# Output projection woven into the attention stage, with three single score banks in the causal layer

## What was changed

`attn_out` is gone; `attend` is now `attend_out`. Of a sequence whose four groups are finished, the sums and values are moved from one SBUF buffer to others. The sums are inverted on 128 partitions, stored, and loaded again repeated over the rows of each head. Then the product with the output weights, the residual, the layer norm, the turning and the router logits follow at fixed places (q, 0 to 15: four groups of four chunks) among the scores of the next sequence, through one spare bank pX. The last sequence is done behind the last group. In layer 0 the column scores have two banks in place of three, and the two matmuls of a pair of column scores stand on either side of a pair of row scores. In layer 1 row and column scores have three single banks each; row scores of the first two chunks share a bank by pairs and one mask matmul covers both, column scores and exponentials of the last two chunks are done by pairs. Layer 1 keeps five groups of loads in place of six. The two loads of expert weights are both issued in the routing stage, where before one of them was issued in `attn_out`.

```diff
+    NB = 5 if causal else 6
     NPAIR = KC * G // 2
-    NST = KC * G
     LOADS = 9
     QK, QKM = 3 * HD, 3 * HD + 2
     MAXPOS = 2
     STEP = QK if causal else P // 2
     SETS = 2 if causal else 1
+    NUSE = 12 if causal else 16
+    NROW = 12 if causal else NPAIR
+    BANKS = 3 if causal else 2
+    USES = 5
...
+        pST = [m.ps(f"pST{u}", [P, T]) for u in range(BANKS)]
+        pS = [m.ps(f"pS{u}", [P, T] if causal else [P, 2 * T]) for u in range(BANKS)]
         pO = m.ps("pO", [P, T])
+        pX = m.ps("pX", [P, T])
...
+            def o_move(i):
+                g, b = i % NG, i // NG
+                half = (g % 2) * (P // 2)
+                if b > 1:
+                    sp.wait_ge(s_oT, (b - 1) * DC)
                 sp.wait_ge(s_o, i + 1)
-                sp.dma_start(o[i], osb[i % NG][:, :]).then_inc(s_os[i % NG], 16)
+                sp.dma_start(sums[b % 2][g * 2 * HD:(g + 1) * 2 * HD, :], osb[g][1:P:2 * HD, :]).then_inc(s_os[g], 16)
+                sp.dma_start(num[b % 2][half:half + P // 2, g // 2, :], osb[g][0:P:2, :]).then_inc(s_os[g], 16)
+            def x_load(b):
+                if b > 0:
+                    sp.wait_ge(s_pr, (b - 1) * USES + 2)
+                sp.dma_start(xin[:, :, :], x[b * T:(b + 1) * T, :].rearrange("(t p) d -> p t d", p=P)).then_inc(s_x, 16)
+            def inverses(b):
+                sp.wait_ge(s_rec, b + 1)
+                sp.dma_start(rd[b].rearrange("h (a t) -> (h a) t", a=8), sums[b % 2][:, :]).then_inc(s_rst, 16)
+                if b > 0:
+                    sp.wait_ge(s_oT, b * DC)
+                sp.wait_ge(s_rst, (b + 1) * 16)
+                for c in range(DC):
+                    sp.dma_start(share[:, c, :], rd[b, c * NH // DC:(c + 1) * NH // DC, :].rearrange("h (a t) -> h a t", a=1)
+                                 .broadcast_to((NH // DC, HD, T))).then_inc(s_rd, 16)
...
             for i in range(GROUPS):
+                b, s = i // NG - 1, i % NG
                 if i + 1 < GROUPS:
                     maxima_in(i + 1)
                 if i > 0:
-                    o_out(i - 1)
+                    o_move(i - 1)
+                if s == 1 and b >= 0:
+                    inverses(b)
                 if i + NB - 1 < GROUPS:
                     if i > 0:
                         sp.wait_ge(s_pv, i * KC)
                     load(i + NB - 1)
-            o_out(GROUPS - 1)
-            for g in range(NG):
-                sp.wait_ge(s_os[g], 16 * B)
+                if b >= 0 and s == 0:
+                    x_load(b)
+                    if b > 0:
+                        xT_store(b - 1)
+                if b >= 0 and s == 3:
+                    x_store(b)
+            o_move(GROUPS - 1)
+            inverses(B - 1)
+            x_load(B - 1)
+            xT_store(B - 2)
...
+            def bank_free(place):
+                i, k = (place - BANKS) // (NROW + 1), (place - BANKS) % (NROW + 1)
+                if i < 0:
+                    return
+                if k == MAXPOS:
                     wait(pe, s_mc, i)
                 else:
-                    wait(pe, s_mx, i * NPAIR + k - (0 if k == MAXPOS else 1))
-                for u in range(2):
-                    if causal:
-                        pe.matmul(out[:, u, c * P:W], ident_b[:, :], rmask[:, :], start=True, stop=False, skip_group_check=True)
-                for u in range(2):
-                    if causal:
-                        last = pe.matmul(out[:, u, 0:W], qs[r][0:2 * QK, 2 * u + p, c * P:(c + 1) * P], ks[r][0:2 * QK, p, 0:W],
-                                         start=False, stop=True, skip_group_check=True)
-                    else:
-                        rows = slice(u * P // 2, u * P // 2 + QK)
-                        last = pe.matmul(out[:, u, :], qs[r][rows, p, c * P:(c + 1) * P], ks[r][rows, p, :], start=True, stop=True)
-                last.then_inc(s_s, 1)
+                    pe.wait_ge(s_mx, min(i * NROW + k + (1 if k < MAXPOS else 0), GROUPS * NROW))
+            def row_mask(i, c, p, u):
+                place = row_place(i, row_use(c, p, u))
+                W = (c + 1) * P
+                bank_free(place)
+                if c < 2:
+                    out = pS[place % BANKS][:, 0:2 * W].rearrange("p (u w) -> p u w", u=2)[:, :, c * P:W]
+                    mask = rmask[:, :].rearrange("p (a w) -> p a w", a=1).broadcast_to((P, 2, P))
+                else:
+                    out, mask = pS[place % BANKS][:, c * P:W], rmask[:, :]
+                pe.matmul(out, ident_b[:, :], mask, start=True, stop=False, skip_group_check=True)
...
+            def row_pair(i, c, p, between=None):
+                if not causal:
+                    bank_free(row_place(i, row_use(c, p, 0)))
+                    row_scores(i, c, p, 1)
+                    row_scores(i, c, p, 0).then_inc(s_s, 1)
+                elif c < 2:
+                    row_mask(i, c, p, 0)
+                    row_scores(i, c, p, 0)
+                    if between:
+                        between()
+                    row_scores(i, c, p, 1).then_inc(s_s, 1)
+                else:
+                    for u in range(2):
+                        row_mask(i, c, p, u)
+                        row_scores(i, c, p, u).then_inc(s_s, 1)
...
+            def col_scores(i, c, p, u):
                 r = i % NB
-                n = i * NST + c * G + 2 * p
+                n = use(i, c, 2 * p + u)
+                both = causal and c >= 2
                 lo = c * P if causal else 0
-                for u in range(2):
-                    wait(pe, s_exp, n + u - 2)
-                    rows = slice(0, 2 * QKM) if causal else slice(u * P // 2, u * P // 2 + QKM)
-                    last = pe.matmul(pST[(n + u) % 3][:, lo:T], ks[r][rows, p, c * P:(c + 1) * P],
-                                     qs[r][rows, 2 * u + p if causal else p, lo:T], start=True, stop=True)
-                last.then_inc(s_st, 1)
+                cols = slice(u * (T - lo), (u + 1) * (T - lo)) if both else slice(lo, T)
+                if u == 0 or not both:
+                    wait(pe, s_exp, n - BANKS + 1)
+                rows = slice(0, 2 * QKM) if causal else slice(u * P // 2, u * P // 2 + QKM)
+                last = pe.matmul(pST[n % BANKS][:, cols], ks[r][rows, p, c * P:(c + 1) * P],
+                                 qs[r][rows, 2 * u + p if causal else p, lo:T], start=True, stop=True)
+                if u == 1 or not both:
+                    last.then_inc(s_st, 1)
...
+            def output(b, h):
+                if h == 0:
+                    pe.wait_ge(s_oT, (b + 1) * DC)
+                if h == 0 or b < B - 1:
+                    wait(pe, s_pr, b * USES + h)
+                for t in range(2):
+                    for c in range(DC):
+                        last = pe.matmul(bank(b, h)[:, t * D:(t + 1) * D], oT[:, c, (2 * h + t) * P:(2 * h + t + 1) * P], wsb[:, c, :],
+                                         start=(c == 0), stop=(c == DC - 1))
+                last.then_inc(s_px, 1)
+            def turn(b, c):
+                if c == 0:
+                    pe.wait_ge(nm.s_xn, b + 1)
+                if b < B - 1:
+                    pe.wait_ge(s_pr, b * USES + 2 + c)
+                for t in range(BT):
+                    last = pe.transpose(bank(b, 2 + c)[:, t * P:(t + 1) * P], nm.xn[0][:, t, c * P:(c + 1) * P], ident[:, :])
+                last.then_inc(s_px, 1)
+            def router(b):
+                pe.wait_ge(s_pr, b * USES + 4)
+                for t in range(BT):
+                    for c in range(DC):
+                        last = pe.matmul(bank(b, 4)[:, t * E:(t + 1) * E], xT[:, c, t * P:(t + 1) * P], gsb[:, c, :],
+                                         start=(c == 0), stop=(c == DC - 1))
+                last.then_inc(s_px, 1)
+            def behind(i, c):
+                b, q = i // NG - 1, i % NG * KC + c
+                if b < 0:
+                    return
+                if q == 7:
+                    output(b, 0)
+                elif q == 9:
+                    output(b, 1)
+                elif q == 13:
+                    turn(b, 0)
+                elif q == 14:
+                    turn(b, 1)
+                elif q == 15:
+                    router(b)
...
+                    for p in range(2):
+                        col_scores(i, c, p, 0)
+                        if causal and c >= 2:
+                            col_scores(i, c, p, 1)
+                        if more:
+                            row_pair(i + 2, c, p, (lambda: col_scores(i, c, p, 1)) if causal and c < 2 else None)
+                        elif causal and c < 2:
+                            col_scores(i, c, p, 1)
+                        if not causal:
+                            col_scores(i, c, p, 1)
+                        if p == 0 and not causal:
+                            if c > 1:
+                                sums_before(i, c - 1)
```

(264 more changed lines are left out.)

583 lines of the change are left out of this document (191 added, 392 removed).

## What the kernel has to compute

```python
# layer 0 (positions rotated, softmax over ALL keys, then the lower triangle is kept)
attn = softmax(einsum('bhqd,bhkd->bhqk', q, k) / 4) * tril(ones)
x = layernorm(x + (attn @ v merged over heads) @ Wo + bo)
x = layernorm(x + mixture_of_32_experts(x, gate, top 4))
# layer 1 (causal softmax)
att = softmax(where(above the diagonal, -1e9, q k^T / 4))
x = layernorm(x + (att @ v merged over heads) @ w_out)
x = layernorm(x + two experts chosen for all tokens by the sum of x @ gate_w.T (x))
```

## Where the time went without the edit

| what | before |
|---|---|
| median of 3 executions | 1218.05 us |
| lowest and highest | 1213.13 and 1224.09 us |
| the profiled execution, its own time | 1225.26 us |
| span of its profile | 1223.5 us |
| TensorE busy | 953.9 us (78%) |
| VectorE busy | 626.5 us (51%) |
| ScalarE busy | 458.9 us (38%) |
| GpSimd busy | 441.7 us (36%) |
| mean granted TensorE clock | 0.847 of full speed |

### Its profile

The page is one execution under the profiler, slowest core; times in us unless marked ns, Lnnn a source line. Parts: engine busy times, 40 slices in busy tenths (PEclk is TensorE's granted clock), DMA queues, the critical chain, the costliest instruction groups (busy, mean ns, idle before and its releaser), DMA issues. The chain is left out here.

```text
span 1223.5 us, 17962 instructions
## 1 busy us (share of the span) xinstructions
PE 953.9 (78%) x5608; PEld 610.8 (50%) x5609; DVE 626.5 (51%) x1150; ACT 458.9 (38%) x1036; POOL 441.7 (36%) x676
## 2 busy tenths in 40 slices
PE   8739999995932588888705762999999695999996
PEld 4413333331721466666503331555554274899996
DVE  4556888851628544444324543565552263444444
ACT  2205878882001333333201110465665113544442
POOL 4813454553300356555377703123332014500000
PEclk9956999997855799999956785699997586999999
DMA  6876555305660144444544757755520527200000
GB/s 189 250 128 101 97 118 99 70 28 170 152 258 0 37 136 135 134 130 126 129 155 134 245 184 139 116 110 119 110 67 27 170 104 237 83 18 1 17 17 17
DMA packets 103666, 139.42 MB, mean 114 GB/s; under 512 B 27856, under 2 KB 67408, under 8 KB 103376
## 3 DMA queue, kind: packets, MB, share of 16 engines
q1 hardware_dynamic: 94944, 107.44, 34.4%
q0 software_dynamic: 7680, 20.98, 6.6%
q10 hardware_dynamic: 976, 10.16, 2.6%
HBM read 85.59 MB, written 52.43 MB: 113 GB/s over the span
## 5 line engine op out<-in xcount | busy, mean ns | idle before, releaser
L528 DVE TENSOR_REDUCE a_mx<-a_pS 128x2 f32<-128x1024 f32 (+3 forms) x256 | 257.3, 1024 | 113.9 <-PE a_pS L394 72.0
L505 ACT ACTIVATE a_pt<-a_pST 128x512 f32<-128x512 f32 (+3 forms) x512 | 236.6, 514 | 121.2 <-PE a_pST L413 116.4
L413 PE MATMUL a_pST<-a_q,a_k 50*128 50x512 f32 (+4 forms) x512 | 158.4, 450 | 10.8 <-ACT a_pt L505 10.1
L413 PEld LDWEIGHTS a_pST<-a_q,a_k 50*128 50x128 f32 (+1 forms) x512 | 77.8, 199 | 121.2 <-ACT a_pt L505 95.2
L585 POOL TENSOR_SCALAR_AFFINE_SELECT a_pt<-a_pt 128x512 f32<-128x512 f32 x128 | 81.3, 635 | 115.9 <-ACT a_pt L505 111.6
L1196 POOL DMA_INDIRECT e_xin<-x,e_cur x96 | 94.0, 979 | 75.7 <-POOL e_cur L1193 55.2
L418 PE MATMUL a_pO<-a_pt,a_v 128*32 128x512 f32 (+3 forms) x1024 | 102.9, 476 | 1.8 <-POOL a_pt L585 1.4
L1632 DVE TENSOR_TENSOR f_h_low<-f_h,f_h_high 128x512 fp32r<-128x512 f32 x64 | 51.9, 813 | 98.5 <-ACT f_h_high L1579 98.5
L398 PE MATMUL a_pS<-a_k,a_q 48*128 48x512 f32 x256 | 66.0, 466 | 26.0 <-DMA a_vr<-v 18.8
L1127 PE MATMUL e_pG<-moe_gate_up,e_xT 128*128 x384 | 83.2, 341 | 2.7 <-DVE e_xT L1176 1.9
L394 PE MATMUL a_pS<-a_k,a_q 96*128 96x128 f32 (+3 forms) x256 | 77.6, 388 | 0.0
(11 more groups left out here) (193 smaller groups left out, 1644.8 us busy)
## 6 DMA issues: line engine op xcount, KB each, us to landing
expert_rows<-e_yout SPq DMA_DIRECT2D x24, 512.0 KB, 3.2
a_q<-q_parts SPq DMA_DIRECT2D x64, 128.0 KB, 4.1
a_k<-k_parts SPq DMA_DIRECT2D x64, 128.0 KB, 4.3
attended<-a_o SPq DMA_DIRECT2D x32, 256.0 KB, 2.1
moe_gate_up<-gate_up ACTq DMA_DIRECT2D x1, 6144.0 KB, 18.9
a_q<-q_parts SPq DMA_DIRECT2D x64, 64.0 KB, 4.3
a_k<-k_parts SPq DMA_DIRECT2D x64, 64.0 KB, 4.3
a_vr<-v SPq DMA_DIRECT2D x32, 128.0 KB, 4.5
```

The source lines that it names most:

```text
L413: last = pe.matmul(pST[(n + u) % 3][:, lo:T], ks[r][rows, p, c * P:(c + 1) * P], qs[r][rows, 2 * u + p if causal else p, lo:T], start=True ...
L505: act.activation(pt[c][:, j, lo:T], pST[n % 3][:, lo:T], ACT.Exp, scale=SCALE).then_inc(s_exp, 1)
L528: dve.tensor_reduce(mx[i % 2][:, :, p * KC + c], out[:, :, 0:W], AX.X, ALU.max).then_inc(s_mx, 1)
```

## Timing with the edit

Slower: a run takes 3.8% more time than it did.

The changed kernel took 1263.88 us (median of four executions, 1260.64 to 1268.11) where the kernel before took 1216.89 us: a ratio of 1.0381, 95% interval 1.0323 to 1.0439. It is 47 us slower.

What follows compares the result with a forecast made beforehand. TensorE was taken to bound the attentions, latency the output stages. Per layer 26 us saved, less 17 own work and 6 waits, doubled, plus 4 in the causal layer, gave 10 us gained: 1208 us, range 1188 to 1230.

Steps and rivals of the forecast that it cites:

- End of a stage: Output stages behind both attentions: each put at 60 us, 34 us staying behind the last group, so 26 us saved per layer.
- In-order waits: Woven sequences: VectorE waits for the inverted sums to return from memory, TensorE soon too; 2 us per sequence, 6 per layer.
- sentence on the slower side: Strongest way to end slower: in-order waits, including two column banks in layer 0, cost 5 us per sequence; 18 us more, 1226 us.
- TensorE's own added work: Three sequences' output matmuls enter a full TensorE in each attention: 20 us per layer, 3 perhaps absorbed, so 17 us lost.
- The banks of layer 0: Two column banks in layer 0: no term in the sum, named only among the in-order waits of the slower outcome.
- The causal layer: Layer 1 scores: a pair shares one mask matmul in two of four chunks, 64 fewer matmuls; 4 us gained.

## Afterwards

### Why the prediction was wrong

The kernel before was said to be bound by TensorE in the attentions and by latency in the output stages; both hold, and the change was forecast to gain 10 us (1208 us). It lost 47 us (1263.88 beside 1216.89). The main cause is that the inverted sums make a round trip through memory inside a pipeline whose engines all wait in order. VectorE stops at the product that needs the repeated load, and TensorE, which sets the pace, stops with it: in layer 0 at the output matmul that needs this product, in layer 1 at a score bank that VectorE has not freed. These are 36.4 us of waits in six sequences. With the store and load issued one group earlier and nothing else changed, the kernel took 1233.95 us, 30 us less; with the uses moved four places later and the load left alone it took 1234.69 us.

Term by term:

- End of a stage: the prediction put each output stage at 60 us and what remains of it at 34 us, 26 us saved per layer. Measured: 61.0 us became 30.6, and 60.3 became 30.4, so 30 us were saved per layer. Right, a little better than said.
- In-order waits (VectorE waits for the inverted sums, and TensorE behind it): 2 us per sequence were forecast, 12 in all. This is the step that failed. TensorE waited 36.4 us for this load alone, about 6 us per sequence. The 2 us were given no working; the figure used for a transfer, about 2.1 us for a store like it, is the latency of the transfer itself, and does not count where the SP queue, which issues the transfers in order, stands when the sums are inverted. In the first sequence the inversion ended at 160.3 us and the store was issued at 166.16, behind moves that wait for a later group; then came 3.6 us until the load was issued and 9.2 us until its product ran. Over the six sequences it was 12.6 to 18.7 us from the end of the inversion to the product, of which 4.7 to 6.0 us passed before the store was issued. The prediction's own sentence on the slower side had this mechanism, at 5 us per sequence and 1226 us. The store itself landed after 2.2 us (median of eight). The Trainium skill, "DMA: Bandwidth & Descriptors", Latency and other measured facts, puts the fixed cost of a DMA at about 2 us and names the receipt round trip to the target memory as its largest part. The median of 2.2 us agrees. Three transfers stand in this chain (move, store, load), with the queue's order on top.
- TensorE's own added work: 17 us per layer, 34 in all, was forecast (20 us of work per layer, of which 3 are absorbed). With the store and load issued earlier, the woven matmuls kept TensorE busy for 21.8 and 24.7 us, and issuing them a second time added 41.7 us, 7 us each for six sequences. The mechanism was right, the size 8 us short, mostly by the amount of work.
- The banks of layer 0: the sum had no term for them; two column banks were named only beside the in-order waits, in the sentence on the slower side. With two column banks in place of three and the new order of column and row matmuls a bare group (nothing woven in) takes 12.4 us, not 11.5; if every group pays this, 13.5 us for 15 groups. In the kernel before, the missing bank alone made it 13.8 us and the new order alone 11.2, one execution each.
- The causal layer: 4 us were forecast from fewer mask matmuls. Bare groups take 10.4 us in place of 10.9, which for 15 groups would be 7 us. The mask was not tried apart from the other changes to the scores of this layer (column scores and exponentials by pairs, three row banks), so which of them gives it is open.

Added up by the profile, in which the two attentions with their output work took 39.6 us longer: 60.3 us saved; 36.4 us waits for the load, about 42 own work, 13.5 banks, less 7 in the causal layer, 85 us lost. That leaves about 15 of the 39.6 us without a run of its own. A lower clock of TensorE is in it: eight output matmuls took 3.58 us right behind the wait of 8.5 us and 1.99 us at a granted clock of 1.00, and over the 15 groups the clock was 0.95 and 0.89 in the two layers, where it had been 1.00 and 0.93. So are shorter waits: in layer 1 TensorE twice stands 1.64 us behind VectorE's residual and norm. How the 15 us divide between them is open. With most of the waits for the load gone, the kernel was still 15 us slower than the kernel before (1233.95 beside 1218.92 us): the load is the main cause of the loss and not all of it.

### What to carry to other kernels

Work that is woven into a full pipeline cost nearly its full time here on the engine that sets the pace, plus every wait that an in-order engine picks up on its way: before weaving, follow each transfer of the woven chain from the queue that issues it, not only from its size. A value that goes through memory has to be asked for as early as its inputs allow, and used as late as the buffers allow; moving one store and its load by one group was worth 30 us here. When a bank is taken from a stage to make room, measure the pace of the stage with nothing woven in: it tells the price of the bank apart from that of the work.

### What the runs showed of the hardware

From its issue to its use the repeated load (two transfers of 256 KB) took 9.2 and 7.8 us in layer 0 where nine loads were issued right behind it, 4.9 us in the third sequence with none behind, and 5.3 us at the end of the layer (350.65 to 355.92 us) with one. With the nine loads issued 4 us later it took 5.9 us. In layer 1 the nine loads right behind made no such difference: 5.9 and 5.7 us, beside 5.1 us without them. Why the two layers differ is not shown.

And the two banks: losing a third column bank cost 2.3 us a group when both column matmuls of a pair stood together, and about half of it, 1.2 us, when a pair of row matmuls stood between them (the second figure is taken between two kernels that differ in more than the bank).
